# The first feed-forward and the keys of a linear-attention block, run as one stage

**Profile.** The page is one execution under the profiler, slowest core; times in us unless marked ns, Lnnn a source line. Parts: engine busy times, 40 slices in busy tenths (PEclk is TensorE's granted clock), DMA queues, the critical chain, the costliest instruction groups (busy, mean ns, idle before and its releaser), DMA issues. The chain is left out here.

```text
span 1184.7 us, 29764 instructions
## 1 busy us (share of the span) xinstructions
PE 940.2 (79%) x11460; PEld 726.5 (61%) x11460; DVE 810.1 (68%) x2598; ACT 528.5 (45%) x1083; POOL 294.0 (25%) x238
## 2 busy tenths in 40 slices
PE   3899999966886597878894255582799579999998
PEld 1466666646774377766792244472799436666666
DVE  6666777637986888978368797875244457776764
ACT  4677777724883122312232032001122167777774
POOL 3344333402430000000000000000588343434440
PEclk9899999987998777879897586787799889999999
DMA  4344443324875724335550000055677444434441
GB/s 139 79 116 115 110 121 107 90 96 140 259 249 152 195 70 121 96 89 143 142 169 10 2 3 4 3 145 121 185 230 233 133 88 108 107 106 115 123 116 55
DMA packets 186264, 138.79 MB, mean 117 GB/s; under 512 B 86576, under 2 KB 170928, under 8 KB 185520
## 3 DMA queue, kind: packets, MB, share of 16 engines
q1 hardware_dynamic: 173104, 112.16, 35.6%
q10 hardware_dynamic: 13056, 25.17, 6.0%
HBM read 65.93 MB, written 46.14 MB: 95 GB/s over the span
## 5 line engine op out<-in xcount | busy, mean ns | idle before, releaser
L340 DVE TENSOR_TENSOR ffn_h_rest<-ffn_ps_h,ffn_h_high 128x512 f16<-128x512 f32 x256 | 175.6, 686 | 126.1 <-ACT ffn_ps_h L437 118.8
L486 PE MATMUL ffn_ps_y<-w_ternary,ffn_h_high 128*128 128x256 f16 x1024 | 236.6, 274 | 7.4 <-DVE ffn_h_rest L340 7.4
L486 PE MATMUL ffn_ps_y<-w_ternary,ffn_h_rest 128*128 128x256 f16 x1024 | 236.6, 274 | 0.0
L436 ACT ACTIVATE ffn_h_high<-ffn_ps_h,b_columns 128x512 f16<-128x512 f32 x256 | 178.9, 699 | 79.0 <-PE ffn_ps_h L472 78.5
L472 PE MATMUL ffn_ps_h<-ffn_xT_high,w_ternary 128*128 128x512 f16 x512 | 197.4, 386 | 20.8 <-DMA ffn_xT_rest<-ffn_xn_rest 19.2
L472 PE MATMUL ffn_ps_h<-ffn_xT_rest,w_ternary 128*128 128x512 f16 x512 | 197.1, 385 | 0.0
L437 ACT ACTIVATE ffn_ps_h<-ffn_ps_h,b_columns 128x512 f32<-128x512 f32 x256 | 172.6, 674 | 0.0
L1609 POOL TENSOR_TENSOR out_v<-out_v,out_bv_rows 128x512 f32<-128x512 f32 x16 | 20.4, 1272 | 492.3 <-DMA out_v<-v_scratch 478.4
L486 PEld LDWEIGHTS ffn_ps_y<-w_ternary,ffn_h_high 128*128 128x128 f16 x1024 | 100.5, 98 | 45.6 <-DVE ffn_h_rest L340 9.9
L486 PEld LDWEIGHTS ffn_ps_y<-w_ternary,ffn_h_rest 128*128 128x128 f16 x1024 | 100.6, 98 | 32.8 <-issue 0.3
L398 POOL TENSOR_TENSOR ffn_xn_rest<-ffn_xn,ffn_xn_high 128x1024 f16<-128x1024 f32 x32 | 68.0, 2126 | 92.8 <-ACT ffn_xn_high L430 92.8
(11 more groups left out here) (162 smaller groups left out, 1697.0 us busy)
## 6 DMA issues: line engine op xcount, KB each, us to landing
ffn_x<-in_x SPq DMA_DIRECT2D x16, 512.0 KB, 3.5
x_scratch<-ffn_x_out ACTq DMA_DIRECT2D x16, 512.0 KB, 2.9
keys_x<-x_scratch SPq DMA_DIRECT2D x16, 512.0 KB, 4.4
aT_scratch<-keys_aT SPq DMA_DIRECT2D x16, 512.0 KB, 5.2
inv_aT<-aT_scratch SPq DMA_DIRECT2D x16, 512.0 KB, 4.9
out_x<-x_scratch SPq DMA_DIRECT2D x16, 512.0 KB, 4.1
x_scratch<-out_x_out ACTq DMA_DIRECT2D x16, 512.0 KB, 3.1
ffn_x<-x_scratch SPq DMA_DIRECT2D x16, 512.0 KB, 3.4
```

What stands on the lines that cost most here:

```text
L340: nc.vector.tensor_tensor(hl[st.s][:, f], ps_h[f % 4][:], hh[st.s][:, f], ALU.subtract).then_inc(hl_done, 1)
L436: nc.scalar.activation(hh[st.s][:, f], ps_h[f % 4][:], ACT.Gelu, bias=c.b1[:, f:f + 1])
L486: ins = nc.tensor.matmul(ps_y[t % 2][:], part[st.s][:, f, t * P:(t + 1) * P], c.w2[:, f], start=(f == 0 and part is hh), stop=(f == FC - 1 ...
```

**Old kernel.**

| | us |
|---|---|
| time, median of 3 runs | 1192.94 (1189.6 to 1193.38) |
| the profiled execution's own time | 1186.47 |
| its span | 1184.7 |
| TensorE matmul busy in the span | 940.2 (79%) |
| VectorE busy | 810.1 (68%) |
| ScalarE busy | 528.5 (45%) |
| GpSimd busy | 294.0 (25%) |
| mean granted TensorE clock | 0.887 of full speed |

**Task.**

```python
x = x + 0.5 * ffn(ln(x))            # ffn(y) = gelu(y @ ternary(W1).T + b1) @ ternary(W2).T + b2, width 1024
a = ln(x)                           # then, H = 128
Q, K, V = a @ Wq.T + bq, a @ Wk.T + bk, a @ Wv.T + bv
for q, k, v in rows:                # in each of 8 batches, A = I and M = 0 at first
    s = sum(k * q)
    u = k / (norm(k) + 1e-6)
    Au = A @ u
    denom = 1 + sum(u * Au)
    A = A - outer(Au, Au) / denom
    M = M + outer(v, s * Au / denom)
    o = M @ q
x = x + O @ Wo.T + bo
x = x + 0.5 * ffn(ln(x))
```

**Patch.** The first feed-forward and the keys become one stage of 22 steps (16 blocks and 6 to drain). Step n does block n's first product and block n-1's second one as before, and between them the keys' work of earlier blocks, taken from the x_out tile in SBUF: half of the turning of a(n-2) in part 6, the other half and the product with Wk of n-3 in the next step, squares, root, reciprocal and scaling of n-3, turning and products of u of n-4, sums of n-5. x1 is still stored, but not loaded again. The h products use three PSUM buffers instead of four, as turned a and u share one bank, and k and u'u have one each. The scratch of the weights' preparation lies in KK, which is allocated earlier. The absolute values of the second weights, and the mean over them, come later in the order, behind the start of the first product. The loops of this stage are unrolled. The arithmetic of the keys is that of the stage before, but the second addition of the epsilon is left out and the one that remains is on GpSimd.

```diff
--- before.py
+++ after.py
+def feed_forward_keys(nc, src, dst, m, c, a):
...
+        ps_h = [psum(f"ps_h{i}", [P, BLOCK]) for i in range(3)]
+        ps_y = [psum(f"ps_y{i}", [P, D]) for i in range(2)]
+        ps_t = psum("ps_turned", [P, HC, P])
+        ps_k = psum("ps_k", [P, HC, H])
+        ps_p = psum("ps_p", [P, HC, P])
...
+        prep = Preparation(nc, ctx, a, c, [y[:, 0:1] for y in ps_y],
+                           m.KK[:, 0:NP // 2].rearrange("p (i k) j -> p i (k j)", i=2),
+                           m.KK[:, NP // 2:NP].rearrange("p (i k) j -> p i (k j)", i=2))
+        NALL = NBLOCK + 6
+            @block.sync
...
+                load(0)
+                prep.load(sp, 0)
+                prep.load(sp, 1)
+                prep.load_small(sp)
+                load(1)
+                turn(0)
+                sp.dma_start(w[:], a["WqkvT"].rearrange("(c p) n -> p c n", p=P)[:, :, H:2 * H]).then_inc(w_in, 16)
+                sp.dma_start(bias[:], a["bqkv"][H:2 * H].partition_broadcast(P)).then_inc(w_in, 16)
+                for n in range(NALL):
+                    on(n + 1, turn)
+                    on(n + 2, load)
+                    on(n - 3, store_a)
+                    on(n - 5, store_u)
+            @block.vector
...
+                def rest(n, f):
+                    v.wait_ge(g_done, FC * n + f + 1)
+                    if f == 0 and n > 1:
+                        v.wait_ge(y_done, BT * (n - 1))
+                    nc.vector.tensor_tensor(hl[n % 2][:, f], ps_h[f % 3][:], hh[n % 2][:, f],
+                                            ALU.subtract).then_inc(hl_done, 1)
...
+                def add_bias(k):
+                    v.wait_ge(product_done, k + 1)
+                    wait(v, u_done, k)
+                    nc.vector.tensor_tensor(key[:], ps_k[:], bias[:].unsqueeze(1).to_broadcast([P, HC, H]), ALU.add
+                                            ).then_inc(k_done, 1)
+                def invert(k):
+                    v.wait_ge(norm_eps_done, k + 1)
+                    wait(v, u_done, k)
+                    nc.vector.reciprocal(rnorm[:], m.knorm[:, k * HC:(k + 1) * HC]).then_inc(rnorm_done, 1)
...
+                stats(0)
+                normalise(0)
+                prep.sums(v, 0)
+                prep.threshold(v, 0)
+                prep.compare(v, 0)
+                prep.ternary(v, 0)
+                prep.sums(v, 1)
+                stats(1)
+                for n in range(NALL):
+                    on(n + 1, normalise)
+                    for f in range(FC):
+                        on(n, rest, f)
+                        if n == 0:
+                            if f == 1:
+                                prep.threshold(v, 1)
+                            elif f == 4:
+                                prep.compare(v, 1)
+                            elif f == 6:
+                                prep.ternary(v, 1)
+                        if n == 1 and f == 3:
+                            v.wait_ge(prep.pool, 3)
+                            v.wait_ge(w_in, 32)
+                            units()
+                        if f < 3:
+                            for j in ((0,), (1, 2), (3,))[f]:
+                                on(n - 5, prefix, j)
+                        if f == 3:
+                            on(n - 3, add_bias)
+                        if f == 4:
+                            on(n - 2, normalise_out)
+                        if f == 6:
+                            on(n - 3, invert)
+                        if f in (2, 4, 6):
+                            on(n - 1, finish, (f - 2) // 2)
+                            on(n - 1, row_stats, (f - 2) // 2)
+                        if f == 6:
+                            on(n + 2, stats)
+                    on(n - 1, finish, BT - 1)
+                    on(n - 1, row_stats, BT - 1)
+                    on(n - 1, aggregate)
+            @block.gpsimd
...
+                def root(k):
+                    pool.wait_ge(ksq_done, k + 1)
+                    nc.gpsimd.tensor_tensor(norm[:], ksq[:], c.plus_half[:], ALU.pow).then_inc(norm_done, 1)
+                    pool.wait_ge(norm_done, k + 1)
+                    nc.gpsimd.tensor_scalar(m.knorm[:, k * HC:(k + 1) * HC], norm[:], NORM_EPS, None,
+                                            ALU.add).then_inc(norm_eps_done, 1)
+                prep.constants(pool)
+                rsqrt(0)
+                split(0)
+                pool.wait_ge(prep.hb2_done, 1)
+                rsqrt(1)
+                for n in range(NALL):
+                    on(n - 2, rsqrt_out)
+                    on(n + 1, split)
+                    on(n, add_bias)
+                    if n == 0:
+                        prep.leaf_constants(pool)
+                    on(n - 3, root)
+                    on(n + 2, rsqrt)
+            @block.scalar
...
+                def copy_aT(k, half):
+                    s = k % 2
+                    act.wait_ge(ta_done, 2 * k + half + 1)
+                    if half == 0:
+                        if k > 1:
+                            act.wait_ge(product_done, k - 1)
+                        wait(act, aT_stored[s], 16 * (k // 2))
+                    nc.scalar.activation(aT[s][:, 2 * half:2 * half + 2],
+                                         ps_t[:].rearrange("p (j d) x -> p j d x", d=DC), ACT.Copy).then_inc(aT_done, 1)
...
+                prep.absolute(act, 0)
+                high(0)
+                prep.absolute(act, 1)
+                prep.half_bias(act)
+                for n in range(NALL):
+                    for f in range(FC):
+                        on(n, gelu, f)
+                        if f == 0:
+                            on(n + 1, high)
+                        if f == 1:
+                            on(n - 3, copy_aT, 1)
+                        if f == 2:
+                            on(n - 2, store)
+                        if f == 4:
+                            on(n - 4, copy_uT)
+                            on(n - 3, squares)
+                        if f == 7:
+                            on(n - 2, copy_aT, 0)
+                            on(n - 3, scale_u)
+                for s in range(2):
+                    act.wait_ge(stored[s], 16 * NBLOCK // 2)
+            @block.tensor
...
+                def first_product(n, f):
+                    s = n % 2
+                    if f == 0:
+                        pe.wait_ge(turned[s], 32 * (n // 2 + 1))
+                    if n and f < 2:
+                        pe.wait_ge(hl_done, FC * n + f - 1)
+                    elif f >= 3:
+                        pe.wait_ge(hl_done, FC * n + f - 2)
...
+                def turn_a(k, half):
+                    if half == 0:
+                        pe.wait_ge(an_done, k + 1)
+                        if k > 1:
+                            pe.wait_ge(uT_done, k - 1)
+                    wait(pe, aT_done, 2 * k + half)
...
+                def turn_u(k):
+                    pe.wait_ge(u_done, k + 1)
+                    wait(pe, aT_done, 2 * min(k + 2, NBLOCK))
+                    wait(pe, uT_done, k)
...
+                prep.mean(pe, 0)
+                pe.wait_ge(prep.ready[0], 1)
+                for n in range(NALL):
+                    for f in range(FC):
+                        on(n, first_product, f)
+                        if f:
+                            on(n - 1, second_product, (f - 1) // 2, (f - 1) % 2)
+                        if n == 0 and f == 2:
+                            prep.mean(pe, 1)
+                        if f == 0:
+                            on(n - 3, turn_a, 1)
+                        if f in (1, 2):
+                            on(n - 3, product, f - 1)
+                        if f == 3:
+                            on(n - 4, turn_u)
+                        if f == 4:
+                            on(n - 4, gram)
+                        if f == 6:
+                            on(n - 2, turn_a, 0)
+                    on(n - 1, second_product, BT - 1, 1)
+def feed_forward(nc, name, src, dst, c):
-def feed_forward(nc, name, src, dst, c, a=None):
...
-def keys(nc, x1, m, c, a):
...
-        feed_forward(nc, "ffn1", a["x"], x1, c, a)
         with ExitStack() as own:
-            m.KK, m.T = (own.enter_context(nc.sbuf_tensor(n, [P, NP, P], F32)) for n in ("KK", "T"))
+            m.KK = own.enter_context(nc.sbuf_tensor("KK", [P, NP, P], F32))
             m.dinv = own.enter_context(nc.sbuf_tensor("dinv", [P, NP], F32))
             m.knorm, m.uq = (own.enter_context(nc.sbuf_tensor(n, [P, NP], F32)) for n in ("k_norms", "u_dot_q"))
-            keys(nc, x1, m, c, a)
+            feed_forward_keys(nc, a["x"], x1, m, c, a)
+            m.T = own.enter_context(nc.sbuf_tensor("T", [P, NP, P], F32))
             factorise(nc, "inv", m, c, a)
             m.W = own.enter_context(nc.sbuf_tensor("W", [P, NP, P], F32))
             gram(nc, m, c)
```

(175 more changed lines are left out.)

281 lines of the change are left out of this document (added).

**Effect.** The edit saved 1.6% of the run time.

The changed kernel takes 1172.13 us (1170.27 to 1176.76, 4 runs) against 1191.81 us for the kernel before (4 runs): ratio 0.984, 95% interval 0.981 to 0.988, so 19.7 us or 1.6% faster, which is small but clear of the scatter of the runs. The profiled execution has a span of 1169.6 us (before 1184.7).

A forecast was written before the change was run, and what follows sets the result against it. TensorE was taken to bound the merged stage: 112 + 3 - 69 - 20 + 8 = 34 us saved, less 14 us of stalls, leaves 20 us. Forecast 1173 us, range 1158 to 1192.

The forecast's parts named there:

- 112 + 3 - 75 - 20: Whole change: separate keys stage 112 us and earlier start 3 saved, less 75 for keys and stalls, 20 for the drain.
- TensorE stays the limit, and keys cost what they take of it: Merged stage: a step wants 18.2 us of TensorE, 14.4 of ScalarE, 14.1 of VectorE; the keys cost 69 us.
- 13.9 + 4.3 = 18.2 us a step: Merged step: TensorE needs 13.9 us for a feed-forward block plus 4.3 us for the keys.
- Stalls of 0.9 us a block: Block boundaries of the merged stage: three h buffers and ScalarE and VectorE keys bursts hold TensorE, 14 us over 16 blocks.
- Three buffers in place of four as a source of the stall: Merged stage: one h buffer less is part of the 0.9 us stall on each of 16 blocks.
- A start 3 us earlier, worth 3 us: Start: TensorE no longer waits for the sum of the second weights before its first product, saving 3 us.
- A drain of 20 us: Behind the last block: a serial chain estimated at 20 us, with about 8 us of TensorE's 69 inside it.

**Why the prediction was right.**

It said 1173 us, and the kernel takes 1172.1. The main mechanism was the one forecast; that the two agree within 1 us is partly luck, as two of its terms missed by 3 to 4 us in opposite senses and single executions lie 6.5 us apart. The main cause: a keys stage of its own took 112.0 us (from TensorE's last feed-forward work at 255.8 us to the first of the next stage at 367.7) though it needs about 4.1 us of TensorE for each of 16 blocks. In one stage with the feed-forward, the same work costs 75.2 us more between first and last product of the stage (310.1 us against 234.9), and a drain of 19.0 us. The first product comes 3.87 us earlier, so 111.96 + 3.87 - 75.22 - 18.98 = 21.63 us, by which the next stage starts earlier. This adds up by construction; what it tests is each term of the forecast, 112 + 3 - 75 - 20 (75 being 69 - 8 + 14). Point by point:

- **TensorE stays the limit, and keys cost what they take of it.** Right. The sum 13.9 + 4.3 = 18.2 us a step was close, though the row it was read from has 8.46 us of TensorE in two steps, 4.2 a step: with one ScalarE copy moved up, TensorE was busy 180.0 of 180 us at full clock and a step (one block with its keys' work) took 18.05 us, so the keys take 4.1 us. With three of four squares left out, about 0.9 us of ScalarE's time, the step stayed at 19.0.
- **Stalls of 0.9 us a block.** The size of one was right: 19.0 - 18.05 = 0.95 us. It arises in the 11 full steps, some 10 us, and not in all 16 blocks; TensorE's idle time between first and last product did grow by 13.6 us (19.1 against 5.5), close to the 14 forecast, but 5.7 us of that lie before 60 us, in the first blocks. The place was named only in part. ScalarE's in-order list is the cause, as said, but it is one wait, that of the keys' product for the copy of turned a, queued behind the next block's float16 copy and two gelus. With that copy moved ahead the kernel took 1156.3 us instead of 1172.1, of which 10.6 us arise in the stage.
- **Three buffers in place of four as a source of the stall.** Wrong: this is one of the two steps that failed. In the kernel before, one buffer less costs 0.5 us a block (14.4 us for 13.9, the kernel 1205.8 us against 1189.1). In the merged stage, with three buffers and that copy moved, TensorE was busy 180.0 of 180 us, so a fourth buffer had nothing to give. The likely reason, argued and not tested by itself, is that TensorE turns, multiplies and sums keys between the parts of the first product, which gives ScalarE and VectorE the time that the fourth buffer gave.
- **A start 3 us earlier, worth 3 us.** The first product did come 3.9 us earlier (16.95 us for 20.82), but the term is worth nothing: this is the other step that failed. With the old order of the weights' preparation put back the first product came at 21.09 us and the next stage still began within 0.2 us of the same time (1169.2 us for the kernel). Behind the first product, VectorE has the second weights' sums, statistics and the next block's normalising before its first h_rest (the float16 rest of the first product, which frees its buffer), which came 0.9 us earlier only, and the rest is gone two blocks later. So of the 75.2 us some 4 only give back the early start: with the old order the merged stage costs 71.3 us more than the feed-forward alone (306.2 us against 234.9) where 75 were forecast, and 111.96 - 0.27 - 71.26 - 18.97 = 21.46 us. The start was forecast 3 us too high and the stage some 4 us too dear, and these two nearly cancel.
- **A drain of 20 us.** Right: 19.0 us from the last feed-forward product at 327.1 us to 346.1. TensorE's work in it was mis-sized: 11.2 us, where 8 were forecast.
- **Not foreseen:** the setting of identities in KK and lane_ident, 4.2 us of VectorE, stood at the head of the old keys stage (265.0 to 269.2 us, while TensorE was idle anyway) and now lies between two h_rest of block 1, which takes 19.5 us for 16.2 before. No run moves it, so its price is not shown. The first blocks also scatter by themselves: where TensorE's granted clock was back at 1.00 by 42 to 44 us, in place of 0.50, block 1 took 18.0 us.
- **Why the two profiles differ by 15.1 us and the times by 19.7.** The profiled execution of before was a quick one (1186.5 us, median 1191.8). Its inverse took 202.4 us, that of the changed kernel 210.2, with the same instructions; over eight profiles of eight kernels it was 200.0 to 210.2 us. For its first 39 us both run in step (22.15 us apart throughout), then they part; in the middle of the stage TensorE's granted clock is 0.79 at 469 to 489 us before and 0.66 at 447 to 467 us after. The five other kernels with the merged stage had 200.0 to 209.5 us, and the kernel before with a buffer less 206.0, so this reads as a scatter of the stage behind; its cause stays open, and nothing here shows that the change causes it.

At the start, making the first weights ternary on VectorE took 4.21 us before, when GpSimd's 2.12 us subtraction had begun 0.06 us ahead of it, and 2.35 us after, when the subtraction had ended before it began. The Trainium skill ("SBUF — State Buffer", section "SBUF: two separate sides") states that a VectorE instruction with two SBUF inputs and a GpSimd one that reads SBUF lock each other out of a shared port for a whole instruction. The trace agrees, with 4.21 - 2.35 = 1.86 us lost to a subtraction of 2.12 us. The new place of the scratch, in KK, is not the reason: with the old order of preparation put back into the changed kernel it took 4.09 us, again beside the subtraction.

**What to carry to other kernels.**

Add up what the limiting engine needs in a stage that it does not fill, and compare with the stage's whole length, its start and drain too: the difference, less the drain that remains, is what moving the work into a stage bound by that engine can give. Then look in the merged step for the one piece of another engine's list that the limiting engine waits for and move it ahead of work that is not yet due; here one such move gave 10.6 us in the stage, half of what the merging gave. An earlier start of one engine is worth nothing before the next link, here VectorE's list up to the first h_rest, is earlier too.

**What the runs showed beyond that.**

- The price of a buffer depends on what lies between its uses: 0.5 us a block with the feed-forward alone, nothing with 4.1 us of other TensorE work in the block and no late copy.
- Taking 0.7 us of TensorE work (6 of 8 records, issued 0.11 us apart) out of a step that is 96% TensorE shortened it by only 0.4 us, as another wait came up, for h_rest, whereas moving one copy that costs TensorE nothing gave 0.95 us, more than the 0.66 us that the list of waits gave it.
- GpSimd beside VectorE: 4.21 us against 2.35 us for the same instruction, shown again with the old order put back (4.09 us, the subtraction alongside).
